# Attention weights with bq as a column of wq, row sums read off a diagonal, and a reordered start

## What was changed

The bias bq is copied into a column 256 of a copy of wq (`wq_b`), so that the product with wk gives bq's term as one more column; the products with bq alone go. The two columns of bprod are added on VectorE before their product with ones. The row sums of the first half (`bank_s`, equal in all partitions) are multiplied by the identity and summed along the free axis on VectorE, where before ScalarE copied them and TensorE turned them by eight one-element products. ScalarE instead of VectorE rounds w0, m and wv to their high parts. On VectorE layer 0's end for the first two pairs stands ahead of transposes 12 and 13, on GpSimd the four additions of b0 stand ahead of tiles 8 to 11, adjacency rows 4 load after row block 6, and relus, row sums and halves of g stand in another order. TensorE's order of large products stays.

```diff
@@ -289,7 +294,7 @@
                 if 2 * a + c >= HALVES:
                     sp.wait_ge(stored, (2 * a + c - HALVES + 1) * LOAD)
                 elif a == 2:
-                    sp.wait_ge(setup_pe, 1)
+                    sp.wait_ge(setup_pe, 2)
                     sp.wait_ge(w_ready, 1)
                 for g in (0, 2, 1, 3):
                     sp.dma_start(xs[R * g:R * g + R, s:s + QT], x_v[a, c, g]).then_inc(x_got[c], 16)
@@ -325,9 +330,9 @@
             load_nat(0, 4)
             load_nat(0, 5)
             load_x(1, 0)
-            load_rows(4)
             load_x(1, 1)
             load_nat(0, 6)
+            load_rows(4)
             load_nat(0, 7)
             load_rows(5)
...
@@ -431,30 +436,26 @@
             adj_lo_half(3, 1)
             for n in range(4, 8):
                 adj_lo(n)
-            add_b0(0, 0)
-            adj_lo(8)
-            add_b0(0, 1)
-            for n in range(9, 12):
+            for pair in range(4):
+                add_b0(0, pair)
+            for n in range(8, 12):
                 adj_lo(n)
-            add_b0(0, 2)
-            add_b0(0, 3)
             rstd_x1(0, 0)
             rstd_x1(0, 1)
             adj_lo(12)
             adj_lo(13)
             adj_lo(14)
+            adj_lo(15)
             rstd_x(1, 0)
-            adj_lo(15)
             rstd_x(1, 1)
             adj_lo(16)
             add_bv(0, 0)
             adj_lo(17)
             add_bv(0, 1)
+            rstd_x1(0, 2)
             add_b0(1, 0)
-            rstd_x1(0, 2)
             adj_lo(18)
             rstd_x1(0, 3)
-            adj_lo(19)
 
             for b in range(B):
                 for t in range(TILES):
@@ -466,6 +467,8 @@
                                        ALU.subtract).then_inc(p_lo_ready, 1)
                     if t in (4, 10) and b + 2 < B:
                         rstd_x(b + 2, 0 if t == 4 else 1)
+                    if b == 0 and t == 0:
+                        adj_lo(19)
                     n = TILES * (b + 1) + t + AHEAD
                     if n < TILES * B:
                         adj_lo(n)
@@ -572,40 +575,45 @@
             for n in range(4, KT):
                 h0_relu(0, n)
                 adj_hi(n)
+            act.wait_ge(weights_in, 4 * 16)
+            act.activation(w_hi[:, :, :], w_f, ACT.Copy).then_inc(w_hi_ready, 1)
             g_split(0, 0)
-            act.wait_ge(sums_done, 1)
-            act.activation(sums[:, :], bank_s[:, :], ACT.Copy).then_inc(sums_ready, 1)
-            for n in range(8, 12):
-                adj_hi(n)
+            adj_hi(8)
+            act.wait_ge(setup_pe, 1)
+            act.activation(m_hi[:, :, :], att[:, 0:CH, 0:C], ACT.Copy).then_inc(products_hi, 1)
+            adj_hi(9)
+            act.wait_ge(setup_pe, 2)
+            act.activation(wv_hi[:, :, 0:C], att[:, CH:2 * CH, 0:C], ACT.Copy).then_inc(products_hi, 1)
+            adj_hi(10)
+            adj_hi(11)
             row_sums(0, 4)
-            row_sums(0, 5)
+            h1_relu(0, 0)
             adj_hi(12)
-            h1_relu(0, 0)
+            h1_relu(0, 1)
             adj_hi(13)
-            h1_relu(0, 1)
-            adj_hi(14)
             side_hi(("h", 0, 0))
             side_hi(("h", 0, 1))
+            row_sums(0, 5)
+            adj_hi(14)
             adj_hi(15)
-            row_sums(0, 6)
-            row_sums(0, 7)
-            h0_relu(1, 0)
             side_hi(("z", 0, 0))
             side_hi(("z", 0, 1))
+            row_sums(0, 6)
+            h0_relu(1, 0)
             adj_hi(16)
+            g_split(0, 1)
             h0_relu(1, 1)
-            g_split(0, 1)
             side_hi(("v", 0, 0))
             side_hi(("v", 0, 1))
             adj_hi(17)
             side_hi(("v", 0, 2))
             side_hi(("v", 0, 3))
+            row_sums(0, 7)
             h0_relu(1, 2)
             h0_relu(1, 3)
+            adj_hi(18)
+            row_sums(1, 0)
             h0_relu(1, 4)
-            row_sums(1, 0)
-            adj_hi(18)
-            h1_relu(0, 2)
 
             for b in range(B):
                 for t in range(TILES):
@@ -618,7 +626,7 @@
                     act.activation(score_bank(b, t), score_bank(b, t), ACT.Exp,
                                    bias=gk[:, t % KT:t % KT + 1]).then_inc(exp_ready, 1)
                     if b == 0 and t == 0:
-                        h1_relu(0, 3)
+                        h1_relu(0, 2)
                     if t in (7, 15) and b + 1 < B:
                         h1_relu(b + 1, 0 if t == 7 else 2)
                     side_hi(side_at(b, t, 1))
@@ -631,6 +639,7 @@
                     act.activation(hi[:, w], pf[:, t % 2], ACT.Copy).then_inc(p_hi_ready, 1)
                     if b == 0 and t == 0:
                         adj_hi(19)
+                        h1_relu(0, 3)
                     n = TILES * (b + 1) + t + AHEAD
                     if n < TILES * B:
                         adj_hi(n)
@@ -715,10 +724,7 @@
             def invert_sums(a, c):
                 if a > 0 or c > 0:
                     dve.wait_ge(rsum_ready, nth(KT, a, QT * c + QT - 1 - QT))
-                    dve.reciprocal(rinv0[:, :], rsum[:, QT * c:QT * c + QT]).then_inc(rinv0_ready, 1)
-                else:
-                    dve.wait_ge(sums_turned, 1)
-                    dve.reciprocal(rinv0[:, :], bank_t[:, 0:QT]).then_inc(rinv0_ready, 1)
+                dve.reciprocal(rinv0[:, :], rsum[:, QT * c:QT * c + QT]).then_inc(rinv0_ready, 1)
 
             def layer0_end(a, n):
 
@@ -798,24 +804,40 @@
                 ins.then_inc(setup_dve, 1)
                 dve.wait_ge(setup_dve, links[0])
 
-            def split_w():
+            def place_biases():
                 dve.wait_ge(biases_in, 4 * 16)
-                dve.wait_ge(weights_in, 4 * 16)
-                dve.tensor_tensor(bprod[:, :], bqk[:, 0], bqk[:, 1], ALU.mult).then_inc(bprod_ready, 1)
-                link(dve.tensor_copy(w_hi[:, :, :], w_f))
+                dve.tensor_copy(wq_b[:, :, C:C + 1], bqk[:, 0, :, None]).then_inc(bq_placed, 1)
+                link(dve.tensor_tensor(bprod[:, :], bqk[:, 0], bqk[:, 1], ALU.mult))
+                dve.tensor_tensor(bsum[:, :], bprod[:, 0:1], bprod[:, 1:2], ALU.add).then_inc(bprod_ready, 1)
+
+            def rest_of_w():
+                dve.wait_ge(w_hi_ready, 1)
                 dve.tensor_tensor(w_lo[:, :, :], w_f, w_hi[:, :, :], ALU.subtract).then_inc(w_ready, 1)
 
-            def split_products(k):
-                dve.wait_ge(setup_pe, 1)
-                dve.tensor_copy(m_hi[:, k], att[:, k, 0:C])
-                link(dve.tensor_copy(wv_hi[:, k, 0:C + 1], att[:, CH + k, 0:C + 1]))
-                dve.tensor_tensor(m_lo[:, k], att[:, k, 0:C], m_hi[:, k], ALU.subtract)
-                dve.tensor_tensor(wv_lo[:, k, 0:C + 1], att[:, CH + k, 0:C + 1],
-                                  wv_hi[:, k, 0:C + 1], ALU.subtract)
-                if k:
-                    link(dve.tensor_copy(bz[:, :], att[:, 0, C:C + CH]))
-                    dve.tensor_copy(s0[:, :], att[:, 0, C + CH:C + CH + 1]).then_inc(weights_ready, 1)
-                    dve.wait_ge(weights_ready, 1)
+            def take_sums():
+
+                dve.wait_ge(sums_done, 1)
+                dve.tensor_tensor(pf[:, 0].rearrange("p (k m) -> p k m", k=QT),
+                                  bank_s[:, :].rearrange("p (k m) -> p k m", k=QT),
+                                  ident[:, None, :].to_broadcast([P, QT, P]), ALU.mult).then_inc(sums_read, 1)
+                dve.wait_ge(sums_read, 1)
+                link(dve.tensor_reduce(rsum[:, 0:QT], pf[:, 0].rearrange("p (k m) -> p k m", k=QT),
+                                       AXIS, ALU.add))
+
+            def rest_of_m():
+                dve.wait_ge(products_hi, 1)
+                dve.tensor_tensor(m_lo[:, :, :], att[:, 0:CH, 0:C], m_hi[:, :, :], ALU.subtract)
+
+            def rest_of_wv():
+                dve.wait_ge(products_hi, 2)
+                dve.tensor_tensor(wv_lo[:, :, 0:C], att[:, CH:2 * CH, 0:C], wv_hi[:, :, 0:C], ALU.subtract)
+                dve.wait_ge(setup_pe, 2)
+                link(dve.tensor_copy(wv_hi[:, :, C:C + 1], att[:, 0:CH, C:C + 1]))
+                dve.tensor_tensor(wv_lo[:, :, C:C + 1], att[:, 0:CH, C:C + 1],
+                                  wv_hi[:, :, C:C + 1], ALU.subtract)
+                dve.tensor_copy(bz[:, :], att[:, 2, C:C + CH])
+                link(dve.tensor_copy(s0[:, :], att[:, 2, C + CH:C + CH + 1]))
+                dve.memset(pad[:, :], 0.0).then_inc(weights_ready, 1)
 
             dve.memset(ones[:, :], 1.0)
             dve.memset(ones_r[:, :].bitcast(F32), 1.0).then_inc(ones_ready, 1)
@@ -836,42 +858,40 @@
             for r in range(4, 8):
                 transpose_tile(r)
                 h0_split(0, r)
-            split_w()
-            transpose_tile(8)
-            transpose_tile(9)
+            place_biases()
+            rest_of_w()
+            take_sums()
+            invert_sums(0, 0)
             g_rest(0, 0)
```

(82 more changed lines are left out.)

## The program it belongs to

```python
h = maximum(layernorm(x), 0)                     # x: (8, 1024, 256), adj: (8, 1024, 1024)
x = x + (adj @ (h @ W + b0)) / adj.sum(-1, keepdims=True)
h = maximum(layernorm(x), 0)
q, k, v = h @ Wq.T + bq, h @ Wk.T + bk, h @ Wv.T + bv
w = adj * exp(q @ k.T)
x = x + (w / w.sum(2, keepdims=True)) @ v
```

## The kernel as it stood

| | before |
|---|---|
| median of 3 executions | 721.27 us |
| the profiled execution, its own time | 719.66 us |
| its span in the profile | 717.9 us |
| TensorE busy | 704.6 us (98%) |
| VectorE / ScalarE / GpSimd busy | 63% / 66% / 64% |
| share of TensorE in the chain that ended last | 89% |

### Its profile

How to read it: one execution, slowest core, us unless ns; L and a number is a source line. 1 busy time by engine, 2 the same in 40 slices (tenths; PEclk the granted TensorE clock), 3 DMA queues, 4 the chain that set the end, 5 groups by cost and what they waited for, 6 DMA issues and landing times.

```text
span 717.9 us, 12533 instructions
## 1 busy us (share of the span) xinstructions
PE 704.6 (98%) x4248; PEld 626.7 (87%) x4248; DVE 452.7 (63%) x1132; ACT 474.4 (66%) x862; POOL 461.1 (64%) x429
## 2 busy tenths in 40 slices
PE   5999999999999999999999999999999999999998
PEld 5887898989889898888988889898898989888897
DVE  6787566766766566675766756666566755735433
ACT  5577767677676667676676776767777576745443
POOL 5777768566765766667665766766667565653433
PEclk9899999999999999999999999999999999999999
DMA  9994654256551665434662455524645245200101
GB/s 205 263 250 106 146 147 126 52 132 177 136 129 31 148 147 147 118 78 116 153 183 61 118 126 145 143 59 118 173 136 138 53 99 138 72 18 1 29 11 50
DMA packets 99711, 83.93 MB, mean 117 GB/s; under 512 B 8768, under 2 KB 91968, under 8 KB 99648
## 3 DMA queue, kind: packets, MB, share of 16 engines
q1 hardware_dynamic: 98464, 82.35, 46.1%
q10 hardware_dynamic: 1184, 0.79, 0.4%
HBM read 74.71 MB, written 8.39 MB: 116 GB/s over the span
## 4 chain that ended last, share of the span: by engine, by line
PE 89%; DVE 1%; ACT 1%; issue 0%; POOL 0%; DVEq 0%
PE att L912 8%; PE att L910 8%; PE att L911 8%; PE agg L910 8%; PE agg L911 8%; PE agg L912 8%; PE bank_s L910 7%; PE bank_s L911 7%; PE bank_s L912 7%; PE bank_t L910 6%; PE bank_t L912 6%; PE bank_t L911 6%; PE bank_t L1098 2%; ACT h L531 0%; DVE xs L732 0%
## 5 line engine op out<-in xcount | busy, mean ns | idle before, releaser
L465 POOL TENSOR_TENSOR lo<-pf,hi 128x512 fp32r<-128x512 f32 x128 | 165.8, 1295 | 184.8 <-ACT hi L631 184.7
L396 POOL TENSOR_TENSOR lo<-a_t,hi 128x512 fp32r<-128x512 f32 x124 | 160.2, 1293 | 10.8 <-ACT hi L504 9.6
L886 DVE TENSOR_TENSOR pf<-bank_s,a_t 128x512 f32<-128x512 f32 x118 | 81.4, 690 | 104.6 <-ACT bank_s L618 104.0
L912 PE MATMUL att<-v_hi,lo 128*128 128x258 f32 x512 | 144.4, 282 | 0.0
L910 PE MATMUL att<-v_hi,hi 128*128 128x258 f32 x512 | 144.2, 282 | 0.0
L911 PE MATMUL att<-v_lo,hi 128*128 128x256 f32 x512 | 144.1, 281 | 0.0
L618 ACT ACTIVATE bank_s<-bank_s,gk 128x512 f32<-128x512 f32 x118 | 77.9, 660 | 87.8 <-PE bank_s L912 86.6
L631 ACT ACTIVATE hi<-pf 128x512 fp32r<-128x512 f32 x128 | 80.8, 631 | 65.2 <-DVE pf L886 61.5
L911 PEld LDWEIGHTS att<-v_lo,hi 128*128 128x128 f32 x512 | 96.5, 188 | 4.2
L910 PEld LDWEIGHTS att<-v_hi,hi 128*128 128x128 f32 x512 | 96.3, 188 | 4.3
L912 PEld LDWEIGHTS att<-v_hi,lo 128*128 128x128 f32 x512 | 96.7, 189 | 0.0
(11 more groups left out here) (180 smaller groups left out, 1466.9 us busy)
## 6 DMA issues: line engine op xcount, KB each, us to landing
rows<-in_adj_dram SPq DMA_DIRECT2D x124, 256.0 KB, 4.7
nat<-in_adj_dram SPq DMA_DIRECT2D x240, 128.0 KB, 2.7
xs<-in_x_dram SPq DMA_DIRECT2D x60, 128.0 KB, 4.2
out_dram<-xs SPq DMA_DIRECT2D x60, 128.0 KB, 2.3
rows<-in_adj_dram SPq DMA_DIRECT2D x6, 128.0 KB, 3.8
xs<-in_x_dram SPq DMA_DIRECT2D x4, 64.0 KB, 2.7
xs<-in_x_dram ACTq DMA_DIRECT2D x4, 64.0 KB, 3.2
rows<-in_adj_dram ACTq DMA_DIRECT2D x2, 128.0 KB, 3.8
```

Of the source, the lines that this page charges most:

```text
L396: pool.tensor_tensor(lo[:, adj_buf(n)], a_t[:, n % RING], hi[:, adj_buf(n)], ALU.subtract).then_inc(a_lo_ready, 1)
L465: pool.tensor_tensor(lo[:, w], pf[:, t % 2], hi[:, w], ALU.subtract).then_inc(p_lo_ready, 1)
L886: dve.tensor_tensor(pf[:, t % 2], score_bank(b, t), a_t[:, (TILES * b + t) % RING], ALU.mult).then_inc(p_ready, 1)
L912: return pe.matmul(dst, l_lo, r_hi, start=False, stop=stop)
```

## Expected

TensorE was taken to bound the kernel, busy 98% of the span; 2.8 us of small products plus 2.6 us of clock less 1.4 us of losses gave 4.0 us, so 717.2 us, range 714.2 to 719.9 us.

## Timing with the edit

Run time stayed within half a per cent, down by 0.21%.

The kernel after takes 719.14 us (median of 17 executions, 718.83 to 719.80), the kernel before beside it 720.90 us (17 executions, 719.24 to 722.76). The ratio is 0.9979 with a 95% interval of 0.9971 to 0.9986: 1.5 us faster, between 1.0 and 2.1 us (the two medians themselves lie 1.76 us apart). The time lies in the forecast range, but the gain is well under half of the 4.0 us that the sum gave. Faster by over 0.3% was held most likely, at 0.77; the 0.21% measured lie in the middle class, which was given 0.19.

What follows compares the result with a forecast made beforehand.

Steps and rivals of the forecast that it cites:

- the sum: The prediction's total gain over the whole kernel: 2.8 + 2.6 - 1.4 = 4.0 us.
- the middle class: Outcome for the whole kernel's time within 0.3% of the kernel before; chance 0.19.
- the first h: Transposes of h at about 37.5 us: probably wait 1 us for the relus, with TensorE some 5 us earlier.
- the small products and the turning: TensorE ahead of y: bq products 0.7 us, half the ones-by-bprod group 0.3 us, turning with its wait 1.8 us; together 2.8 us.
- the clock: The 24 products of y: 5.2 us at granted clock 0.50, 2.6 us at full clock; most of 2.6 us expected back.
- the sum's 1.4 us of losses: Deduction from the gains, set against VectorE's diagonal, h's wait of 1 us and loads giving nothing more back.
- moving layer 0's end forward should not lengthen that: At tile 19's product: the weight load standing 1.25 us ahead of it should not get longer.
- The way to slower that the forecast named: Layer 0's second half supplied too late: TensorE waits 6 us or more near 50 to 67 us, ending at 723.5 us.
- the waits only absorb the lead: Follow-up rival, turning put back: a loss at the start only shortens later waits; end moves under 1 us. No chance given.

## Looking back

### Why the prediction was right in its direction and wrong in its size

The forecast was 717.2 us, 4.0 us under 721.27 us; measured were 719.14 us against 720.90 us, a gain of 1.5 us (1.0 to 2.1 us).

**The main cause.** The change brings TensorE to tile 8 of the adjacency 5.29 us earlier (31.86 against 37.15 us), but the second half takes 2.95 us of it back: from the first v (the values' side) to the first product of the values with the attention weights TensorE needs 19.49 us where it needed 16.54 us, with waits of 1.13 us at layer 0's second product with W and 1.77 us at tile 18. In the new order that length did not depend on when TensorE arrived, over the three starts tried: with the new order but the old work on the weights, which starts v 2.9 us later, the stretch took 19.49 us too, and with the old turning of the row sums put back as idle work, 0.8 us later, 19.49 us again. In the old order it took 16.52 us with only the work on the weights changed, where v started later than in the kernel before (53.81 against 51.77 us). So it is the new order's own sequence that sets the 19.49 us. A further 0.97 us is lost at the first h (the transposes of layer 1's h).

**Right: the small products and the turning.** The forecast took 2.8 us off TensorE ahead of y (layer 0's first product with W); y started 3.06 us earlier, 0.10 us of which was there when the products of the weights began. Of the turning's 1.8 us only 0.98 us is its own: put back alone it took that long, at full clock. In the kernel before the granted clock was at half from 30.2 us on, so during nearly all of the turning; nor did it wait for ScalarE's copy of the sums, which was done at 27.6 us.

**Right, somewhat smaller: the clock.** Expected were most of 2.6 us from y at the upper level. y took 5.18 us at 1.2 GHz before and 2.95 us at 2.4 GHz after, 2.2 us. The 24 products start 0.21 us apart at the lower level and 0.12 us apart at the upper, so doubling the clock does not halve them. The Trainium skill, "TensorE: Matmul & The Clock Gate", section "Wait — 56ns, not 53.3ns?", gives the distance from one start to the next as the columns over 1.2 GHz at the lower level and the columns over 2.4 GHz plus about 2.5 ns at the upper, an estimate of 213 and 109 ns for 256 columns. The trace agrees at the lower level; at the upper it shows about 120 ns for this kernel's rounded float32, and the measurement decides.

**Right: the first h.** A wait of about 1 us for the relus was forecast, and the lead shrank there by 0.97 us. It is the only one of the sum's 1.4 us of losses on TensorE to which the forecast gave a size; the other 0.4 us it did not work out.

**Wrong: the step "moving layer 0's end forward should not lengthen that".** The forecast looked at the one wait of the second half in the kernel before (1.25 us of the weight load at tile 19), said that it would not get longer, and put nothing into its sum for the rest of the second half. That wait did not get longer (TensorE waited 1.05 us at tile 19 before, 0.72 us after); what failed is the term put at nothing, which measured 2.95 us. It had to be read in each engine's new order. Transpose 18 went behind layer 0's end of the third pair, ScalarE's high part waited 1.56 us for it, and GpSimd put a 1.29 us addition of b0 in front of the low part, so tile 18 started 6.06 us after tile 16 (54.62 to 60.68 us) where it was 4.41 us (57.78 to 62.19 us). With transpose 18 and its low part put earlier the wait was gone, and the stretch took 18.47 us, 1.02 us less. The wait of 1.13 us at the second product with W is read from the trace alone: g's high part, which it needs, stood on ScalarE behind tile 16's high part, and that waited 1.49 us for the transpose of tile 16, which the new order puts behind z's low parts and statistics. The way to slower that the forecast named, a late supply of the second half, was the true mechanism at about half of the size it was given.

**A rival that fell: the waits only absorb the lead.** With the turning put back the waits kept their length and the first values came 0.82 us later. Nor does the old order carry the lead through: with the old order of the second half put behind the new first half the kernel took 720.92 us; in its trace, of the longest of twelve executions (724.21 us), ScalarE stood 4.49 us for a row block still being loaded and layer 0's second product with W waited 5.07 us. The new order pays in the first half: with only the work on the weights changed, h waited 4.54 us in a trace of the longest of twelve executions, and the kernel took 721.28 us. The new order with the old work on the weights took 721.58 us, so neither part alone makes the kernel faster (720.42 us beside both).

**What stays open.** How much of the other 1.9 us of that stretch (2.95 less 1.02) can be had with an early TensorE was not tried. At the end of the span 0.6 us more are lost: from the last product's start to the end pass 4.2 to 4.5 us in the five traces with the new work on the weights and 3.8 to 3.9 us in the two with the old, and why isn't known. Nor is it shown what the clock's part in the measured medians is: 42 of 52 executions of the kernel before, timed beside the experiments, had a mean granted clock below 0.999 and a median of 720.49 us, the other ten 719.47 us, while all 17 of the kernel after had 0.999 or more. That fits a large share of the gain coming from the clock that no longer falls, but where it fell in executions without a trace isn't known.

### What to carry to other kernels

A lead won at the start lives only as long as every later supplier is as early: follow the lead landmark by landmark (start against start, for the same operation) to the steady part, and read each reordered engine's program for what now stands in front of the operation that the bottleneck waits for. Here a stretch whose length stayed at 19.49 us while its start moved by 2.9 us was limited by its own order; a wait that shrinks when the start comes later would point to supply from outside, such as a load. Test the two halves of a change apart: here each half alone was slower than the kernel before, and only both together were faster.

### What the runs showed of the hardware

The lower clock came amid one-element products (30.2 to 37.0 us in the kernel before, at 0.50), amid the dense products of y 1.5 us behind such products (32.8 to 36.2 us with the new order and the old work on the weights), and behind idle time of 4.5 and 5.1 us on TensorE (0.53 in the window from 40 to 45 us with only the work on the weights changed, 0.51 from 55 to 60 us with the old second half put back), but not behind waits of up to 1.8 us in the kernel after (1.00 from 50 to 65 us). The mean granted clock differs between executions of one program: with the turning put back as idle work, six of twelve had 1.0 and six 0.996 to 0.998, 0.57 us apart in the median. Executions of the kernel before spread over 3.5 us, those of the kernel after over 1.0 us.
